# Shift's split into bf16 parts and the difference of maps done by GpSimd from VectorE's copy, attention programs of TensorE and SyncE written out

## What was changed

The split and the difference move to GpSimd. VectorE only copies the 16 x 128 numbers out of PSUM into `mrest`, and raises the new semaphore `b_mread`, for which `slot_free` now waits instead of `b_mrows`; GpSimd's new `split_shift` makes all three parts from that copy, and its new `subtract_maps` makes the difference from `ot_e`, as a product and a sum. `SHIFT_B` moves one entry ahead in `ORDER`. The attention programs of TensorE and SyncE are written out, all 32 units, without a loop.

```diff
-ORDER = [0, 1, SHIFT_B, 2, 3, 4, 5, OT_B, 6, 7, 8, SHIFT_A, 9, 10, 11, OT_A, 12, 13, 14, 15, 16, 17]
+ORDER = [0, SHIFT_B, 1, 2, 3, 4, 5, OT_B, 6, 7, 8, SHIFT_A, 9, 10, 11, OT_A, 12, 13, 14, 15, 16, 17]
@@ sync
-            with sp.Fori(0, (UNITS - 2 - sets) // ROUND) as i:
-                for k in range(ROUND):
-                    unit(ROUND * i + (sets + k), (sets + k) % 2, (sets + k) % BUFS, False, 2)
-            for u in range(sets + (UNITS - 2 - sets) // ROUND * ROUND, UNITS):
-                unit(u, u % 2, u % BUFS, False, UNITS - 1 - u)
+            for u in range(sets, UNITS):
+                unit(u, u % 2, u % BUFS, False, min(2, UNITS - 1 - u))
@@ gpsimd
+            def split_shift(u, h):
+                pool.wait_ge(b_mread, 2 * u + h + 1)
+                if u > 0:
+                    pool.wait_ge(b_shift_in[(u - 1) % 2][h], 48 * ((u + 1) // 2))
+                rest = mrest[:, h]
+                st.done(pool.tensor_copy(mrows[:, h, 0], rest))
+                st.wait()
+                st.done(pool.tensor_tensor(rest, rest, mrows[:, h, 0], ALU.subtract))
+                st.wait()
+                st.done(pool.tensor_copy(mrows[:, h, 1], rest))
+                st.wait()
+                pool.tensor_tensor(mrows[:, h, 2], rest, mrows[:, h, 1], ALU.subtract).then_inc(b_mrows, 1)
+
+            def subtract_maps(u, h):
+                pool.wait_ge(b_ot_read, 2 * u + h + 1)
+                if h == 0 and u > 0:
+                    for half in range(2):
+                        pool.wait_ge(b_attn_out[half], 16 * u)
+                ev = ot_e.rearrange("p (n c) d -> p n c d", c=2)
+                to = attn_st[:, h].rearrange("p k (r d) -> p (k r) d", r=2)
+                by = lamneg.unsqueeze(2).broadcast_to((P, 8, VD))
+                st.done(pool.tensor_tensor(to, ev[:, :, 1], by, ALU.mult))
+                st.wait()
+                pool.tensor_tensor(to, to, ev[:, :, 0], ALU.add).then_inc(b_attn, 1)
@@
+            split_shift(0, 0)
             for n in range(len(DIAGS) * UNITS):
-                mask(n // len(DIAGS), n % len(DIAGS))
+                u, d = divmod(n, len(DIAGS))
+                mask(u, d)
+                if d == 0:
+                    split_shift(u, 1)
+                if d == 3:
+                    if u > 0:
+                        subtract_maps(u - 1, 1)
+                    if u + 1 < UNITS:
+                        split_shift(u + 1, 0)
+                    subtract_maps(u, 0)
@@ tensor
                 if before == SHIFT_B:
-                    pe.wait_ge(b_mrows, 2 * u + 2)
+                    pe.wait_ge(b_mread, 2 * u + 2)
@@
-            with pe.Fori(0, (UNITS - 2) // ROUND) as i:
-                for k in range(1, ROUND + 1):
-                    unit(ROUND * i + k, k % 2, k % BUFS, False, False)
-            unit(UNITS - 1, (UNITS - 1) % 2, (UNITS - 1) % BUFS, False, True)
+            for u in range(1, UNITS):
+                unit(u, u % 2, u % BUFS, False, u == UNITS - 1)
@@ vector, shift_rows
                 if not first:
-                    dve.wait_ge(b_shift_in[1 - par][h], 48 * ((u + 1) // 2))
-                full, rest = ps[0:16, bank, 0:P], mrest[:, h]
-                go(dve.tensor_copy(mrows[:, h, 0], full))
-                go(dve.tensor_tensor(rest, full, mrows[:, h, 0], ALU.subtract))
-                go(dve.tensor_copy(mrows[:, h, 1], rest))
-                dve.tensor_tensor(mrows[:, h, 2], rest, mrows[:, h, 1], ALU.subtract).then_inc(b_mrows, 1)
+                    dve.wait_ge(b_mrows, 2 * u + h - 1)
+                dve.tensor_copy(mrest[:, h], ps[0:16, bank, 0:P]).then_inc(b_mread, 1)
@@ vector, combine_maps
+                if not (first and h == 0):
+                    dve.wait_ge(b_attn, 2 * u + h)
-                dve.scalar_tensor_tensor(attn_st[:, h].rearrange("p k (r d) -> p (k r) d", r=2), ev[:, :, 1], lamneg,
-                                         ev[:, :, 0], ALU.mult, ALU.add).then_inc(b_attn, 1)
```

More of the change, by code:

```diff
@@ L31 @@
 NE = NEXP + NSH
-B_STEPS = 16
+B_STEPS = 4
 LAMBDA_INIT = 0.8 - 0.6 * math.exp(-0.3 * 12)
@@ L52 @@
 PAIRS = JOBS // 2
-ROUND = 2 * BUFS
 LOADS = 16 * 12
-assert (UNITS - 2) % ROUND == 0
 MAXJ = [("diag", 0, 0), ("diag", 0, 2), ("two", 2, 0), ("two", 3, 0), ("four", 0, 1)] + \
@@ L290, in build @@
         b_maxs, b_maxed = sem("b_maxs"), sem("b_maxed")
-        b_mfull, b_mturned, b_mrows = sem("b_mfull"), sem("b_mturned"), sem("b_mrows")
+        b_mfull, b_mturned, b_mread, b_mrows = sem("b_mfull"), sem("b_mturned"), sem("b_mread"), sem("b_mrows")
         b_ot_out, b_ot_turned, b_ot_read, b_attn = (
@@ L800, in _ @@
                     send_x(0, k // 2, k % 2)
+            subtract_maps(UNITS - 1, 1)
             for q in range(NBLK):
@@ L911, in slot_free @@
                 if before == SHIFT_B:
-                    pe.wait_ge(b_mrows, 2 * u + 2)
+                    pe.wait_ge(b_mread, 2 * u + 2)
                 elif before == SHIFT_A:
-                    pe.wait_ge(b_mrows, 2 * v + 1)
+                    pe.wait_ge(b_mread, 2 * v + 1)
                 elif before == OT_B:
@@ L1011, in last_turn @@
                 elif what == OT_B:
-                    pe.wait_ge(b_mrows, 2 * UNITS)
+                    pe.wait_ge(b_mread, 2 * UNITS)
                     turn_ot(u - 1, 1, TAIL)
@@ L1866, in reduce_max, with shift_rows @@
                                       ).then_inc(b_mfull, 1)
-            def shift_rows(u, h, par, first, bank):
+            def shift_rows(u, h, first, bank):
                 dve.wait_ge(b_mturned, 2 * u + h + 1)
                 if not first:
-                    dve.wait_ge(b_shift_in[1 - par][h], 48 * ((u + 1) // 2))
-                full, rest = ps[0:16, bank, 0:P], mrest[:, h]
-                go(dve.tensor_copy(mrows[:, h, 0], full))
-                go(dve.tensor_tensor(rest, full, mrows[:, h, 0], ALU.subtract))
-                go(dve.tensor_copy(mrows[:, h, 1], rest))
-                dve.tensor_tensor(mrows[:, h, 2], rest, mrows[:, h, 1], ALU.subtract).then_inc(b_mrows, 1)
+                    dve.wait_ge(b_mrows, 2 * u + h - 1)
+                dve.tensor_copy(mrest[:, h], ps[0:16, bank, 0:P]).then_inc(b_mread, 1)
             def combine_maps(u, h, first, bank):
                 dve.wait_ge(b_ot_turned, 2 * u + h + 1)
+                if not (first and h == 0):
+                    dve.wait_ge(b_attn, 2 * u + h)
                 v = ps[:, bank, :].rearrange("p (n d) -> p n d", d=32)
@@ L1885, in combine_maps @@
                                   ).then_inc(b_ot_read, 1)
-                dve.wait_ge(b_ot_read, 2 * u + h + 1)
-                if h == 0 and not first:
-                    for half in range(2):
-                        dve.wait_ge(b_attn_out[half], 16 * u)
-                ev = ot_e.rearrange("p (n c) d -> p n c d", c=2)
-                dve.scalar_tensor_tensor(attn_st[:, h].rearrange("p k (r d) -> p (k r) d", r=2), ev[:, :, 1], lamneg,
-                                         ev[:, :, 0], ALU.mult, ALU.add).then_inc(b_attn, 1)
             rows = slice(0, 2 * NEXP)
@@ L1937, in unit @@
                     if what == SHIFT_B:
-                        shift_rows(u, 1, par, first, bank)
+                        shift_rows(u, 1, first, bank)
                     elif what == SHIFT_A:
-                        shift_rows(u + 1, 0, 1 - par, False, bank)
+                        shift_rows(u + 1, 0, False, bank)
                     elif what == OT_B:
@@ L1958, in last_unit @@
                     if what == SHIFT_B:
-                        shift_rows(u, 1, par, False, TAIL)
+                        shift_rows(u, 1, False, TAIL)
                     elif what == OT_B:
@@ L1968, in _ @@
                 if what == SHIFT_A:
-                    shift_rows(0, 0, 0, True, MX + 2 * (k % 2))
+                    shift_rows(0, 0, True, MX + 2 * (k % 2))
                 else:
```

## The computation

```python
q, k = rope(xn @ Wq), rope(xn @ Wk)          # 4 batches, 1024 rows, 32 / 16 maps of 8 columns
p = softmax(where(causal, q @ k.T * scale, -inf))     # for each of the two maps of each of 16 heads
attn1, attn2 = p1 @ vcat, p2 @ vcat
attn = attn1 - lambda_full * attn2           # the difference of maps
attn = attn / rms(attn) * rms_w * (1 - LAMBDA_INIT)
out = x + (attn @ Wo) * silu(ffn(xn))
```

## Where the time went without the edit

| | |
|---|---|
| median of 3 runs | 1965.46 us (1964.71 to 1974.91) |
| the profiled execution, its own time | 1968.11 us |
| its span in the profile | 1966.1 us |
| mean granted clock of TensorE | 0.934 of full |
| busy over the span: PE, DVE, ACT, POOL | 91%, 70%, 53%, 34% |
| units 1 to 30 of the attention stage | 206.29 to 1115.67 us, 909.38 us |

### Profiler output for the unedited kernel

How to read it: one execution, slowest core, us unless ns; L and a number is a source line. 1 busy time by engine, 2 the same in 40 slices (tenths; PEclk the granted TensorE clock), 3 DMA queues, 4 the chain that set the end, 5 groups by cost and what they waited for, 6 DMA issues and landing times. The chain is left out here.

```text
span 1966.1 us, 40689 instructions
## 1 busy us (share of the span) xinstructions
PE 1793.6 (91%) x12363; PEld 1029.8 (52%) x12363; DVE 1373.6 (70%) x2549; ACT 1043.1 (53%) x2538; POOL 675.1 (34%) x741
## 2 busy tenths in 40 slices
PE   6787999899989998999999989999899999999985
PEld 3442333333333333333333357777788888777864
DVE  7798888788878887888788744444478855333347
ACT  3323677677767776767677634444333322344445
POOL 5442442112112232232232306777413432233324
PEclk8886999989889998999898999999999999999999
DMA  4442542221111121111112013344312112354247
GB/s 123 122 136 80 154 142 83 77 76 29 24 33 26 48 53 37 50 49 44 50 39 50 23 37 115 105 122 123 105 56 95 68 52 69 110 162 134 88 160 151
DMA packets 175153, 162.16 MB, mean 82 GB/s; under 512 B 89176, under 2 KB 145800, under 8 KB 174600
## 3 DMA queue, kind: packets, MB, share of 16 engines
q1 hardware_dynamic: 151688, 106.30, 19.5%
q0 software_dynamic: 20128, 50.35, 8.1%
q10 hardware_dynamic: 3168, 3.15, 0.5%
HBM read 94.73 MB, written 76.90 MB: 87 GB/s over the span
## 5 line engine op out<-in xcount | busy, mean ns | idle before, releaser
L1860 DVE TENSOR_REDUCE mx<-ps 128x2 f32<-128x1024 f32 (+2 forms) x576 | 677.3, 1216 | 98.4 <-PE ps L930 92.6
L1438 ACT ACTIVATE fbuf<-ps 128x512 f32<-128x512 f32 (+3 forms) x1024 | 456.4, 509 | 255.8 <-PE ps L964 251.9
L964 PE MATMUL ps<-rbuf 51*128 51x512 bf16 (+3 forms) x1536 | 438.1, 349 | 26.5 <-issue 15.2
L930 PE MATMUL ps<-rbuf 48*128 48x128 bf16 (+2 forms) x2560 | 367.1, 280 | 49.7 <-DVE mx L1860 40.4
L964 PEld LDWEIGHTS ps<-rbuf 51*128 51x128 bf16 x1536 | 129.4, 96 | 391.8 <-ACT fbuf L1438 218.5
L980 PE MATMUL ps<-fbuf 128*32 128x512 f32 (+3 forms) x2048 | 262.5, 589 | 1.4 <-POOL fbuf L763 1.0
L930 PEld LDWEIGHTS ps<-rbuf 48*128 48x128 bf16 x2560 | 171.4, 98 | 158.3 <-DVE mx L1860 99.0
L1438 ACT ACTIVATE gbuf<-ps 128x512 f32<-128x512 f32 (+2 forms) x512 | 207.9, 468 | 61.9 <-PE ps L964 61.5
L770 POOL DMA_INDIRECT y_scr<-wstage,bidx x138 | 139.7, 1012 | 248.2 <-ACT wstage L1482 231.0
L763 POOL TENSOR_SCALAR_AFFINE_SELECT gbuf<-gbuf 128x512 f32<-128x512 f32 x96 | 61.1, 637 | 469.2 <-ACT gbuf L1438 469.0
L763 POOL TENSOR_SCALAR_AFFINE_SELECT fbuf<-fbuf 128x512 f32<-128x512 f32 x160 | 101.9, 637 | 241.6 <-ACT fbuf L1438 241.4
(11 more groups left out here) (273 smaller groups left out, 2882.4 us busy)
## 6 DMA issues: line engine op xcount, KB each, us to landing
rbuf<-q_scr SPq DMA_DIRECT2D x192, 64.0 KB
xs_scr<-in_pad SPq DMA_DIRECT2D x8, 1360.0 KB, 6.7
gbuf<-xs_scr SPq DMA_DIRECT2D x69, 136.0 KB, 2.1
gbuf<-xe_scr SPq DMA_DIRECT2D x69, 136.0 KB, 2.1
gbuf<-y_scr SPq DMA_DIRECT2D x8, 1024.0 KB, 5.3
q_scr<-gbuf SPq DMA_DIRECT2D x48, 128.0 KB
rbuf<-k_scr SPq DMA_DIRECT2D x192, 32.0 KB
gbuf<-a_scr SPq DMA_DIRECT2D x12, 512.0 KB, 4.7
```

The source lines that it names most:

```text
L930: return pe.matmul(ps[:, bank + s, col:col + width], qst[buf][rows, q // 4, rep, P * (q % 4):P * (q % 4 + 1)], kst[buf][rows, k0:k0 + widt ...
L964: pe.matmul(ps[:, n % SRING, t0:C], kst[buf][rows, P * j:P * (j + 1)], qst[buf][rows, h, r, t0:C], start=True, stop=True).then_inc(b_score ...
L1438: act.activation(prob(s)[:, t0:C], ps[:, s % SRING, t0:C], ACT.Exp, scale=SCALE).then_inc(b_exp, 1)
L1860: dve.tensor_reduce(to, of, AX, ALU.max, negate=True).then_inc(b_maxed, 1)
```

## Timing with the edit

The kernel now needs 1.6% less time.

| | before | after |
|---|---|---|
| median | 1965.4 us | 1935.9 us (4 runs, 1931.4 to 1937.9) |
| ratio to before | | 0.984, interval 0.980 to 0.987 |
| the profiled execution, its own time | 1968.1 us | 1937.1 us |
| its span | 1966.1 us | 1935.0 us |
| mean granted clock | 0.934 | 0.953 |

The account below looks back on a forecast made before the run. TensorE and VectorE were taken to come last by turns within a unit, with stops at TensorE's loop turns and half clock. The loop's -28.0 and 30 units' -14.1 us made -42.1 us, hence 1923 us, range 1893 to 1942 us.

Parts of the forecast that it names:

- turns of TensorE's loop: Four attention units with a loop turn: written out, the stop and following half clock go, -28.0 us in all.
- a common unit at full clock: Each of 30 attention units: register instructions -0.3, SHIFT_B +0.1, difference of OT_B -0.27; -0.47 us a unit, -14.1 us.
- The register instructions: TensorE's attention loop: removing them saves between nothing and 1.6 us a unit; taken as 0.3 us.
- the 0.8 us that were saved are spent on the wait: VectorE's first maxima: the cheaper SHIFT_B, moved ahead, makes VectorE wait before the second maximum; net +0.1 us a unit.
- The difference: OT_B's difference leaves VectorE in a stretch where VectorE comes last: -0.27 us a unit.
- `SHIFT_A` and `OT_A`: Their split and difference leave VectorE where TensorE comes last; costed at nothing, up to 1.07 us if TensorE had slack.
- GpSimd's work in a plain unit: Moved split (2.3 us) and subtractions (0.68 us each) on GpSimd: rows just in time, masks not late, costed at nothing.
- The 3.6 us: Length of GpSimd's split for SHIFT_B from which the late-split rival decides: 2.3 + 42.1 / 31.
- the rival's mechanism: First second-half score waits for stored rows from GpSimd's late split: at the upper price 2.8 us, 2011 us; chance 0.06.
- its queue has room; the question is what it delays: GpSimd, busy 5 to 9 of 29 us: second mask moved about 0.3 us, fifth in time; costed at nothing.
- a rival at 0.17 in which it comes back: Common units regain full clock: half of 1.55 us a unit gives 1900 us, all of it 1877 us; chance 0.17.
- The waits for VectorE shrink: Argument for the returning clock: TensorE waits less for VectorE in a unit; no size given.

Follow-up runs that it names:

- e4_old_order: Changed kernel with GpSimd's staging step ahead of the moved work and SHIFT_B back behind the second maximum; 1892.2 us, ratio 0.963.
- e10_late_split: Changed kernel with the first cast of the second half's split done nine times on GpSimd instead of once; 1973.3 us, ratio 1.004.
- e3_move_only: Changed kernel with the loops of TensorE and SyncE put back, so only the work moved; 1969.3 us, ratio 1.003.
- e2_written_out_only: Kernel before with the loops of TensorE and SyncE written out and nothing moved; 1941.3 us, ratio 0.988.

## Afterwards

### Why the prediction was right, and by which errors

The time came 13 us over the forecast, inside its range, but the sum put two terms at nothing that are each about as large as the whole gain and of opposite sign. That they nearly cancel was luck: without the clock's 28.6 us the kernel would take 1936 + 29 = 1965 us, as before the change and outside the range. By terms, in us of the span:

| term | predicted | measured |
|---|---|---|
| turns of TensorE's loop | -28.0 | -28.3 |
| a common unit at full clock | -0.47 x 30 = -14.1 | +0.06 x 26 = +1.6 |
| TensorE's clock in the 26 units | 0 (a rival) | -26 x (1.04 + 0.06) = -28.6 |
| the four units with staging | 0 | +27.4 |
| ahead of the stretch and behind it | 0 | -3.2 |
| sum | -42.1 | -31.1 |

The 0.06 us are of even units, 27.83 before and 27.89 after.

*The loop* was right, in mechanism and size: the medians with the programs written out alone are 25 and 30 us below the kernel before, and SyncE's loop had no part in it. The Trainium skill (Runtime: NRT & Kernel Launch, "Instruction fetch mechanics") says that a taken branch to a place outside what has been fetched ahead stalls the engine; that agrees with the waits of 3.0 to 4.8 us at the turns, which are there with the loop and gone without. It gives no price.

*The register instructions* were costed at -0.3 us a unit, near the lower end of nothing to 1.6. It was the lower end, and the upper bound was misread: the weight loads' waits for issue do not come from register instructions, since in the changed kernel, whose attention program of TensorE has none, they are still there.

```profile
PEld ps L1013 <- issue: 45.6, 179, 0.4
```

*`SHIFT_B`*: "the 0.8 us that were saved are spent on the wait", +0.1 us. The mechanism was right and both sizes were off. At full clock the third maximum starts 3.35 us behind the first in the kernel before, 3.04 us with the old place and 3.82 us with the new one. So the relief is worth 0.31 us and not 0.80, because VectorE then waits 0.50 us for TensorE behind the copy; and the new place costs 0.78 us there, as against 0.9. Together it is +0.47 us.

*The difference* of `OT_B` was costed at -0.27 us. From the reciprocal to the next maximum it is 1.02 us before (610.85 to 611.87) and 0.64 us in the changed kernel's plain unit (559.10 to 559.74), so -0.38 us. `SHIFT_A` and `OT_A` were costed at nothing, and that was right. From the first maximum behind `OT_B` to the five maxima that end the unit, VectorE's timeline has 11.29 us in before's unit at full clock (the 27.83 us of the earlier trace rows), and 11.28 us in the unit of `e4_old_order`:

```profile
548.43 3.48 DVE L1860 TENSOR_REDUCE mx<-ps 128x2 f32<-128x1024 f32 x3
...
559.72 5.99 DVE L1860 TENSOR_REDUCE mx<-ps 128x8 f32<-128x1024 f32 x5 [0.41 <-PE ps L930]
```
```profile
563.23 3.48 DVE L1891 TENSOR_REDUCE mx<-ps 128x2 f32<-128x1024 f32 x3
...
574.51 5.98 DVE L1891 TENSOR_REDUCE mx<-ps 128x8 f32<-128x1024 f32 x5 [0.96 <-PE ps L963]
```

What VectorE no longer does there, it waits for TensorE. So the unit at full clock is +0.47 - 0.38 = +0.09 us by these stretches, and +0.06 us by the windows.

*GpSimd's work in a plain unit* was right: hidden, with a split of 1.63 us where 2.3 was estimated, 0.42 us for a subtraction where the line through two rows gave 0.68, and 1.8 us of slack where the estimate left none once the 2.3 us were spent. The score is late from a split of 1.63 + 1.8 = 3.4 us on, where the estimate had 2.3. The 3.6 us, at which the whole gain would be gone, measured about 1.63 + 2.77 = 4.4 us: with that, `e10_late_split` takes what the kernel before takes. It shows the rival's mechanism at work, but not in "one place" only: the mask behind the split was the second. The Trainium skill's rule of about twice VectorE's time (GPSIMD Engine Reference, "Performance versus the Vector engine") gave an estimate of 0.56 us a subtraction; the row has 0.42 us, 1.5 times VectorE's 0.28.

*The step that failed* is the one on what GpSimd's moved work delays: "its queue has room; the question is what it delays", answered with the second and the fifth mask of the unit in the earlier trace rows. That unit has no staging. In units 0 to 3 a step with DMAs stood behind the fourth mask, its stores were moved behind three operations that wait for VectorE, and the next step's loads, with a mask behind them, waited for the stores. The prediction asked what stands behind a later DMA for SyncE's queue only. The first four units took 27.4 us more, of which the order of two lines gave 22.6 us back.

*The clock*: the forecast kept 0.94, with a rival at 0.17 in which it comes back. It came back, to 0.98, as in this rival: 1.10 of the 1.55 us a unit. The waits that VectorE makes TensorE's products take for its maxima, before and after:

```profile
PE ps L930 <- DVE mx L1860: 25.0, 53, 1.1
```
```profile
PE ps L963 <- DVE mx L1891: 30.2, 71, 0.6
```

The argument for it was half right. VectorE's relief is what did it, since `e3_move_only` has it with the loops and `e2_written_out_only` hasn't it without. "The waits for VectorE shrink" is not what happened: they went from 25.0 to 30.2 us, and TensorE's idle time in a unit did not change. What in the order of waits makes the clock fall isn't shown by any run.

Of the signs named ahead, these were right: no unit with a turn's 35 us outside the staging, no long issue wait, the idle time behind the copy, the third maximum no earlier, the maximum right behind the scaling of `OT_B`, at full clock more idle time of VectorE behind it, no score waiting for `mrows` in plain units. Wrong were a plain unit of 28.5 us or more, a subtraction of 0.5 to 0.8 us, and the clock near 0.94. The last was named as a sign that the prediction is wrong, and by it the account of the plain unit was wrong, though the time came in the range.

Two choices of order in the change, the place of `SHIFT_B` and the staging behind the moved work, cost more than the 30 us that the change gained. With the old place of `SHIFT_B` and the staging spread over eight units the kernel takes 1879 us, and 1872 us with VectorE's loop written out too, against 1936 us as changed and 1965 us before.

### What to carry to other kernels

When work is moved into an engine's in-order program, walk through it in every stage in which that program differs, not in one plain unit, and follow each DMA that now goes out later to the next instruction that waits for it. When a sum of small terms is made at a mean clock, work it out at full clock and the clock apart; here the first was nothing and the second 29 us. And an order that was set for one cost of a step is to be tried again at its old value when the cost changes: the new place of `SHIFT_B` came with the cheaper step and cost 0.74 us a unit.

### What the runs showed of the hardware that was not expected

The granted clock does not follow TensorE's idle time. The unit of `e2_written_out_only` at 0.94 has 29.06 - 27.54 = 1.52 us without a matmul, and that of the changed kernel at 1.00 has 27.90 - 26.36 = 1.54 us. The nine casts' unit holds the full clock with 29.01 - 26.44 = 2.57 us, 0.97 of it in one wait.

A turn of a loop cost more when the units around it were faster: 28.3 us for four in the kernel before, and in `e3_move_only` 148.7 us for the four units, 36 us over four of 28.2 us. The stops themselves were no longer, 14.7 us as against 15.2. It is one profile of each.

Small operations on GpSimd are cheaper than a line through its large and its tiny ones says: 0.28 us for a cast and 0.42 us for a subtraction of 16 x 128, 0.40 and 0.45 us for a product and a sum of 128 x 128, while an operation with a scalar on 128 x 4 took 0.49 us.
